# Folding b2 into the output product of a mixture-of-experts block, and loading W2 during attention

## The chip, the cores and the metric
The kernel runs on one core of a Trainium2 chip. The metric is the time of one execution on the device, in microseconds; lower is better. The engines are TensorE (PE in the profile, with its weight loads as PEld), VectorE (DVE), ScalarE (ACT), GpSimd (POOL) and SyncE (SP), which only issues transfers here. Each engine runs its own instructions in order; semaphores order them between engines.

## The reference
Two sequences of 1024 tokens with 128 features go through one layer: attention with 16 heads of 8 features and relative positions, residual and layer norm, then a mixture of eight experts, residual and layer norm. The part that the change touches:
```python
gating = softmax(X @ Wg + bg)                          # 8 experts, the best 2 are used
h = silu((X @ W1[e] + b1[e]) * (X @ W3[e] + b3[e]))    # 128 -> 256
expert_outputs = h @ W2[e] + b2[e]                     # 256 -> 128
mixed = sum over the 2 best e of gating[e] * expert_outputs[e]
x = layernorm(x + mixed @ Wf + bf)                     # 128 -> 128
```

## The kernel before, in words
Three stages follow each other: a prologue, attention (until about 605 us) and the expert stage `ffn`. Each has a block with one program for every engine. The stages share SBUF tensors through `keep`.

In attention a "unit" is a head of a batch, 32 in all. GpSimd's `set_v` (line 757) copies each head's part of `keep["v"]` and counts it in `v_set`; after the 32nd, `keep["v"]` is free. When its loops are through, SP loads W3, W1, their biases, b2 (each expert's row on eight partitions, `b2rep`, 64 partitions in all) and Wf (lines 727 to 734), then waits for the transposed gate weights of batch 0 (`gwTc`, line 735), writes them to HBM and reads them back spread over all partitions (`gate_weights`, line 739).

In `ffn` a "unit" n is a group of 512 tokens g (four), an expert e (eight) and a half c of the 256 hidden features: 64 units, 16 in a group. All eight experts are computed for all tokens, with gate weights of zero for the six that aren't used. Every fp32 operand of the large products is split in a high and a low part, so a product is three matmuls. For unit n:
- TensorE makes h3 and h1 (lines 1525 to 1527, six matmuls of 512 columns, five PSUM banks in turn).
- ScalarE adds b3 (line 1627); VectorE makes hg = (h1 + b1) * h3 (line 1747).
- For each two units, ScalarE takes silu twice: rounded (`h_hi`, line 1599, at the next even unit) and full (`hf`, line 1605, at the next odd one). GpSimd makes `h_lo` = hf - h_hi in two pieces (line 1420).
- TensorE's down product of the expert (`down_entry`, lines 1480 to 1487, six matmuls) goes in one of two PSUM banks; VectorE multiplies it with the gate weights (`weigh`, line 1719) at the next unit and adds it to `acc` (`accumulate`, line 1730) one unit later.

The order of the down products is the list `entries` (lines 1335 to 1339): expert e at unit 16 g + 2 e + 5. Between e = 4 (unit 13) and e = 5 (unit 15) stands an entry for b2, at unit 14: four products of `b2diag` (b2 times a mask that picks a token tile, 64 rows) with the gate weights `gwT`. It needs no `weigh`, but it takes a bank and an `accumulate`. Entry k may start once the bank of entry k - 2 is read (`freed`). `b2diag` is made by GpSimd at the start of `ffn` (line 1426).

Into these loops, at given units, the rest of batch 1 is put: the context and its projection (`CONTEXT_AT`, `PROJECT_AT`), the norm (its root at unit 10 and the scaling at units 12 to 15 on ScalarE), the transposes of its tokens (`TOKENS_AT`, units 15 and 18, into the bank `SIDE`), its gates (units 20 to 31). `final(g)` (units 33, 40, 55) multiplies `acc` of a group with Wf; the last group's is after the loop, with the last expert's part separate (`gated`, line 1585).

W2 is loaded into `keep["v"]` by the first instructions of `ffn`'s SP program, in two halves. VectorE casts and splits them in units 0 to 3 (lines 1753, 1756), in the same program as hg.

Of the kernel before, what the change touches and what calls it, by code (L numbers as in the profile page):

```python
# [13 lines left out]
P = 128  # L14
# [496 lines left out]
def attention(nc, a, scr, keep):  # L511
# [3 lines left out]
    with ctx:  # L515
# [142 lines left out]
        def _(sp):  # L658
# [75 lines left out]
            sp.dma_start(keep["wf"][:], a["L0_ffn_Wf"]).then_inc(keep["wf_in"], 16)  # L734
            sp.wait_ge(keep["gwTc"], 1)
# [527 lines left out]
def ffn(nc, a, scr, keep, out):  # L1263
# [5 lines left out]
    with ctx:  # L1269
# [15 lines left out]
        b2diag = sb("b2diag", [NT * NE, NT, D])  # L1285
        xT = sb("xT2", [P, NT, P])
# [24 lines left out]
        w2_in = [sem(f"w2_in{i}") for i in range(2)]  # L1311
        w2_hi_done, w2_lo_done = sem("w2_hi_done"), sem("w2_lo_done")
        b2_in, wf_in, tm = keep["b2_in"], keep["wf_in"], sem("tm")
        ctxT, ctxT_c, proj, yadd = sem("ctxT"), sem("ctxT_c"), sem("proj"), sem("yadd")
# [21 lines left out]
        for g in range(GROUPS):  # L1336
            for e in (0, 1, 2, 3, 4, NE, 5, 6, 7):
                entries.append((g, e, PER_GROUP * g + (14 if e == NE else 2 * e + DOWN_LAG)))
        ENTRY = {(g, e): k for k, (g, e, _) in enumerate(entries)}

        def weighed(k):

            g, at = k // (NE + 1), k % (NE + 1)
            return NE * g + at + 1 - (at > 5)
# [5 lines left out]
        def adds(k):  # L1350

            return NE * (k // (NE + 1)) + k % (NE + 1)
# [21 lines left out]
        TOKENS_AT = {15: 2, 18: 3}  # L1374
        LOW_M, BIAS_M = {12: 2, 15: 3}, 40
# [13 lines left out]
        def _(sp):  # L1389
            w2v = a["L0_ffn_W2"].rearrange("e (c p) o -> p e c o", p=P)  # L1390
            for i in range(2):
                part = slice(i * NE // 2, (i + 1) * NE // 2)
                sp.dma_start(w2[:, part], w2v[:, part]).then_inc(w2_in[i], 16)

# [19 lines left out]
        def _(pool):  # L1414
# [8 lines left out]
            pool.wait_ge(b2_in, 16 * NE)  # L1423
            pool.wait_ge(tm, 1)
            for i in range(NT):
                nc.gpsimd.tensor_scalar(b2diag[:, i, :], b2rep[:], tile_mask[:, i:i + 1], 0.0, ALU.mult, ALU.add)\
                    .then_inc(bd, 1)
            for m in range(LAST - 1):
                low(m)
                if m in LOW_M:  # L1430
                    g = LOW_M[m]
                    pool.wait_ge(x1T_c, g - HALF_G + 1)
                    i = tile1(g, 0)
                    nc.gpsimd.tensor_tensor(group(x_lo, g), xT[:, i:i + 4, :], group(x_hi, g), ALU.subtract).then_inc(x_lo_rest, 1)
                if m == BIAS_M:
                    pool.wait_ge(x1T, GROUPS - HALF_G)
# [9 lines left out]
        def _(pe):  # L1446
# [13 lines left out]
            def down_entry(k):  # L1460
# [5 lines left out]
                if e == NE:  # L1466

                    pe.wait_ge(bd, NT)
                    for i in range(4):
                        last = nc.tensor.matmul(o[:, i * P:(i + 1) * P], b2diag[:, 4 * (g % HALF_G) + i, :],  # L1470
                                                gwT[g // HALF_G][:], start=True, stop=True)
                else:
                    pe.wait_ge(w2_hi_done, e // (NE // 2) + 1)
                    pe.wait_ge(w2_lo_done, e // (NE // 2) + 1)
                    pair = NE * g + e
                    hi, lo = h_hi[:, pair % PAIRS], h_lo[:, pair % PAIRS]
                    for c in range(2):

                        wait_high(pe, 2 * pair + c)
                        nc.tensor.matmul(o[:], w2_hi[:, e, c, :], hi[:, c, :], start=c == 0, stop=False)  # L1480
                        nc.tensor.matmul(o[:], w2_lo[:, e, c, :], hi[:, c, :], start=False, stop=False)  # L1481
                    for c in range(2):
                        if pair < LAST // 2:
                            pe.wait_ge(lod, 2 * pair + c + 1)
                        else:
# [415 lines left out]
```

## Time and profile before
| | |
|---|---|
| three runs, us | 780.25, 781.84, 781.62; median 781.62 |
| the profiled execution's own time | 782.75 us |
| its span | 781.0 us |
| TensorE's granted clock, mean | 0.972 of full speed |
| busy, us (share of the span) | PE 700.8 (90%), DVE 595.3 (76%), ACT 534.5 (68%), POOL 470.4 (60%) |
| moved | 139.67 MB, of it 135.54 MB through SP's and ScalarE's queue |
| the last 12 of the page's 40 slices (19.5 us each), GB/s | 244 49 53 220 1 0 1 110 108 2 1 54 |

The page gives the busy time of each engine over the whole span. The stages differ, so it is read by stretches; the expert stage begins at 605 us. The slices of traffic show when transfers run: 244 GB/s until about 566 us, little until 605 us, then 220 GB/s. In timelines a matmul's duration includes the drain of the array, so matmuls of a stream overlap: they start 0.233 us apart and are shown with 0.39. The number in brackets is the time that the engine lay idle just before, and what ended it.

### The profile page before, as it was taken

The numbers are of one execution on the slowest core, as the hardware profiler recorded it, in microseconds if no ns is written. First come the engines' busy times: TensorE is split into PE (matmuls) and PEld (weight loads), VectorE is DVE, ScalarE is ACT, GpSimd is POOL, SyncE is SP. The second block draws the span as 40 slices with busy tenths as digits, with TensorE's granted clock in tenths as the row PEclk, the third lists the DMA queues.
The fourth block names the chain that finished last, engine by engine and source line by source line (L and its number), as shares of the span: only waits on it lengthen the run. The fifth ranks groups of instructions, "written<-read, shape, count | busy, mean of one in ns | idle before, by whom it ended". The sixth has DMA issues, their size and how long they took to land. (4 is left out here: it accounts for less than half of the span.)

```text
span 781.0 us, 17209 instructions
## 1 busy us (share of the span) xinstructions
PE 700.8 (90%) x5335; PEld 474.1 (61%) x5398; DVE 595.3 (76%) x1533; ACT 534.5 (68%) x972; POOL 470.4 (60%) x750
## 2 busy tenths in 40 slices
PE   5528599999999999999999999999998799989894
PEld 4216356666666666666666666666554577768683
DVE  4754678888888888888898998878986564766565
ACT  4621367777777777777777777777667587757665
POOL 8556675677657765687556788567410455545653
PEclk9759899999999999999999999999999999999999
DMA  6568878887788777887778777877821700032001
GB/s 195 118 199 248 258 205 248 246 247 221 220 243 241 225 221 237 247 231 228 212 226 251 216 212 217 236 246 217 244 49 53 220 1 0 1 110 108 2 1 54
DMA packets 171976, 139.67 MB, mean 179 GB/s; under 512 B 13360, under 2 KB 158320, under 8 KB 171888
## 3 DMA queue, kind: packets, MB, share of 16 engines
q1 hardware_dynamic: 170192, 135.54, 58.9%
q0 software_dynamic: 1120, 2.90, 1.4%
q8 instruction: 46, 0.75, 0.4%
q14 instruction: 42, 0.34, 0.1%
q10 hardware_dynamic: 576, 0.13, 0.1%
HBM read 97.38 MB, written 40.89 MB: 177 GB/s over the span
## 5 line engine op out<-in xcount | busy, mean ns | idle before, releaser
L1067 ACT ACTIVATE probs<-tps 128x512 f32<-128x512 f32 x500 | 271.7, 597 | 116.8 <-PE tps L911 97.0
L1173 DVE TENSOR_REDUCE st<-nat 128x1 f32<-128x640 f32 (+1 forms) x256 | 218.1, 852 | 0.0
L1169 DVE CUSTOM_DVE_ANT_0 near<-nat,skew 128x384 f32<-128x384 f32 (+1 forms) x256 | 133.1, 520 | 81.2 <-PE nat L870 51.5
L822 POOL TENSOR_SCALAR fix<-cmask,raw 128x128 f32<-128x128 f32 x248 | 88.2, 377 | 155.4 <-ACT raw L1089 155.4
L857 PE MATMUL nat<-kst,qst 126*128 126x192 bf16 (+7 forms) x1056 | 155.4, 270 | 11.1 <-DMA pskew<-skew_ring 7.0
L826 POOL TENSOR_TENSOR raw<-raw,fix 128x1024 f32<-128x1024 f32 x62 | 146.8, 2368 | 5.2
L967 PE MATMUL pv<-probs,vst 128*32 128x512 f32 x1024 | 136.4, 605 | 5.3 <-ACT probs L1067 1.2
L911 PE MATMUL tps<-ident,near 128*128 128x128 f32 x687 | 126.7, 274 | 0.0
L1420 POOL TENSOR_TENSOR h_lo<-hf,h_hi 128x512 fp32r<-128x512 f32 x62 | 79.9, 1307 | 72.6 <-ACT hf L1605 72.6
L904 PE MATMUL tps<-qst,kst 128*128 128x256 bf16 (+3 forms) x437 | 119.1, 296 | 1.9 <-issue 0.3
L857 PEld LDWEIGHTS nat<-kst,qst 126*128 126x128 bf16 x1056 | 79.4, 97 | 62.4 <-issue 31.9
L1089 ACT ACTIVATE raw<-misc 128x512 f32<-128x512 f32 x122 | 73.2, 600 | 36.1 <-PE misc L1012 30.6
L822 POOL TENSOR_SCALAR fix<-pmask,raw 128x128 f32<-128x128 f32 x248 | 86.9, 373 | 0.4 <-issue 0.3
L911 PEld LDWEIGHTS tps<-ident,near 128*128 128x128 f32 x687 | 78.9, 141 | 11.3
L1012 PEld LDWEIGHTS misc<-tab,rawqk 128*128 128x128 bf16 x488 | 32.5, 98 | 69.7 <-issue 58.9
L1747 DVE SCALAR_TENSOR_TENSOR hg<-nat,b,h3b 128x512 f32<-128x512 f32 x52 | 38.9, 749 | 45.2 <-ACT h3b L1627 44.5
L1223 DVE TENSOR_SCALAR near<-near,m_hat 128x384 f32<-128x384 f32 (+1 forms) x192 | 72.5, 421 | 0.1
L862 PE MATMUL nat<-ident,pskew 128*128 128x128 f32 x256 | 70.7, 276 | 0.0
L1012 PE MATMUL misc<-tab,rawqk 128*128 128x128 bf16 x488 | 48.4, 222 | 19.9 <-PEq L84 11.0
L904 PEld LDWEIGHTS tps<-qst,kst 128*128 128x128 bf16 x500 | 48.1, 97 | 14.9 <-ACT probs L1067 10.6
L1627 ACT ACTIVATE h3b<-nat,b 128x512 f32<-128x512 f32 x51 | 34.7, 683 | 32.3 <-PE nat L1527 31.3
L870 PE MATMUL nat<-swap,pskew 128*128 128x128 f32 x192 | 52.2, 272 | 0.0
(299 smaller groups left out, 1090.2 us busy)
## 6 DMA issues: line engine op xcount, KB each, us to landing
skew_ring<-raw SPq DMA_DIRECT2D x64, 512.0 KB, 3.9
skew<-skew_ring SPq DMA_DIRECT2D x32, 1024.0 KB, 6.1
pskew<-skew_ring SPq DMA_DIRECT2D x64, 512.0 KB, 6.3
probs<-gates_by_expert SPq DMA_DIRECT2D x4, 1536.0 KB, 9.1
kst<-kparts SPq DMA_DIRECT2D x32, 96.0 KB
skew_ring<-zeros SPq DMA_DIRECT2D x1, 2048.0 KB
kst<-kparts SPq DMA_DIRECT2D x32, 64.0 KB
raw<-in_L_ffn_W SPq DMA_DIRECT2D x2, 1024.0 KB, 11.2
```

Source lines behind the costliest of these rows:

```text
L822: last = nc.gpsimd.tensor_scalar(fix[:, t, :], mask[:], r[:, kind, t, col:col + 1], 0.0, ALU.mult, ALU.add)
L826: nc.gpsimd.tensor_tensor(r[:, kind], r[:, kind], fix[:], ALU.subtract).then_inc(rel_done, 1)
L857: nc.tensor.matmul(o[:, at:at + c1 - c0], q[0:M_ROW, t * P:(t + 1) * P], k[0:M_ROW, side, c0:c1], start=at // QH not in started, stop=Fals ...
L904: last = nc.tensor.matmul(o[:, c0 - h0:c1 - h0], k[0:T_ROWS, side, kt * P:(kt + 1) * P], q[0:T_ROWS, c0:c1], start=first, stop=False, skip ...
L911: last = nc.tensor.matmul(o[:, c - h0:c - h0 + P], G[:, qt, x0:x0 + P], ident[:], start=first, stop=True, is_transpose=True, skip_group_ch ...
L967: last = nc.tensor.matmul(pv[32 * j:32 * j + 32, :], vst[u % 2][:, 2 * g + j // 2, :], probs[:, 4 * g + j, :], start=g == 0, stop=g == 3)
L1012: last = nc.tensor.matmul(bank[:, i * P:(i + 1) * P], lhs, tab[:, kind, u % H, :], start=True, stop=True)
L1067: nc.scalar.activation(probs[:, n, :], score_bank(g), ACT.Exp, scale=SCALE).then_inc(exp_done, 1)
L1089: nc.scalar.activation(raw[u % 2][:, kind, 4 * half:4 * half + 4, :].rearrange("p t s -> p (t s)"), bank[:], ACT.Copy).then_inc(raw_copied, 1)
L1169: nc.vector.tensor_tensor_reduce(out=near[u % 2][:, t, x0:x1], in0=nat[t % 2][:, 0:hi - lo], in1=skew[u % 2][:, t, x0:x1], scale=1.0, scal ...
L1173: nc.vector.reduce_max(st[:, t, 1:2], nat[t % 2][:, hi - lo:T], AX_X).then_inc(far_done, 1)
L1420: nc.gpsimd.tensor_tensor(h_lo[:, pair % PAIRS, c, :], hf[pair % 2][:, c, :], h_hi[:, pair % PAIRS, c, :], ALU.subtract).then_inc(lod, 1)
```

## The change
W2's two loads move from the start of `ffn`'s SP program into attention's, between Wf's load and the wait for the gate weights, behind a wait for the 32nd `set_v`. In `ffn`, b2's entry leaves `entries`; expert e stays at unit 16 g + 2 e + 5. Instead b2 is multiplied once with Wf: TensorE transposes `b2rep` at unit 9 and multiplies it with Wf at unit 11, ScalarE copies both results, and GpSimd makes `b2diag` from the result, one piece after each `h_lo` piece of units 18 to 25 (the mask is made by VectorE at unit 13). `final` then has, for each of its four tiles, one product of `gwT` with `b2diag` and one of `acc` with Wf, into the same PSUM columns. For the last group the four b2 products stand after the last down product and ahead of those with `acc`. Bookkeeping (`weighed`, `adds`, the counts in waits on `added`) follows.

```diff
+            sp.wait_ge(v_set, UNITS)
+            w2v = a["L0_ffn_W2"].rearrange("e (c p) o -> p e c o", p=P)
+            for i in range(2):
+                part = slice(i * NE // 2, (i + 1) * NE // 2)
+                sp.dma_start(keep["v"][:].rearrange("p (e c) o -> p e c o", c=2)[:, part], w2v[:, part]).then_inc(keep["w2_in"][i], 16)
             sp.wait_ge(keep["gwTc"], 1)
...
-            for e in (0, 1, 2, 3, 4, NE, 5, 6, 7):
-                entries.append((g, e, PER_GROUP * g + (14 if e == NE else 2 * e + DOWN_LAG)))
+            for e in range(NE):
+                entries.append((g, e, PER_GROUP * g + 2 * e + DOWN_LAG))
...
+        B2_AT, DIAG_M = 9, 18
...
-            pool.wait_ge(b2_in, 16 * NE)
-            pool.wait_ge(tm, 1)
-            for i in range(NT):
-                nc.gpsimd.tensor_scalar(b2diag[:, i, :], b2rep[:], tile_mask[:, i:i + 1], 0.0, ALU.mult, ALU.add)\
-                    .then_inc(bd, 1)
             for m in range(LAST - 1):
                 low(m)
...
+                if m == DIAG_M:
+                    pool.wait_ge(b2f_c, 2)
+                    pool.wait_ge(tm, 1)
+                if DIAG_M <= m < DIAG_M + NT:
+                    i = m - DIAG_M
+                    nc.gpsimd.tensor_scalar(b2diag[:, i, :], b2wf[:], tile_mask[:, i:i + 1], 0.0, ALU.mult, ALU.add)\
+                        .then_inc(bd, 1)
...
+            def biases(g, i, bank, first):
+
+                nc.tensor.matmul(ps[bank][:, i * P:(i + 1) * P], gwT[g // HALF_G][:], b2diag[:, 4 * (g % HALF_G) + i, :],
+                                 start=first, stop=False, skip_group_check=True)
             def final(g, bank):
-                pe.wait_ge(added, NE * (g + 1))
-                pe.wait_ge(wf_in, 16)
+                pe.wait_ge(bd, NT)
+                pe.wait_ge(gwTc, g // HALF_G + 1)
+                pe.wait_ge(added, (NE - 1) * (g + 1))
                 for i in range(4):
+                    biases(g, i, bank, True)
                     last = nc.tensor.matmul(ps[bank][:, i * P:(i + 1) * P], acc[:, g, i * P:(i + 1) * P], wf[:],
-                                            start=True, stop=True)
+                                            start=False, stop=True, skip_group_check=True)
...
+                if n == B2_AT:
+                    pe.wait_ge(b2_in, 16 * NE)
+                    pe.wait_ge(yadd, 2)
+                    nc.tensor.transpose(ps[SIDE][:, 0:NT * NE], b2rep[:], ident[0:NT * NE, 0:NT * NE]).then_inc(b2f, 1)
+                if n == B2_AT + 2:
+                    pe.wait_ge(wf_in, 16)
+                    pe.wait_ge(b2f_c, 1)
+                    nc.tensor.matmul(ps[SIDE][0:NT * NE, 0:D], b2T[:], wf[:], start=True, stop=True).then_inc(b2f, 1)
...
             g = GROUPS - 1
-            pe.wait_ge(added, NE * GROUPS - 1)
             pe.wait_ge(hgd, LAST)
             for i in range(4):
+                biases(g, i, LAST_BANKS[i // 2], i % 2 == 0)
+            pe.wait_ge(added, (NE - 1) * GROUPS - 1)
+            for i in range(4):
                 nc.tensor.matmul(ps[LAST_BANKS[i // 2]][:, i * P:(i + 1) * P], acc[:, g, i * P:(i + 1) * P], wf[:],
-                                 start=i % 2 == 0, stop=False, skip_group_check=True)
+                                 start=False, stop=False, skip_group_check=True)
...
+                if n == B2_AT:
+                    act.wait_ge(b2f, 1)
+                    nc.scalar.activation(b2T[:], ps[SIDE][:, 0:NT * NE], ACT.Copy).then_inc(b2f_c, 1)
+                if n == B2_AT + 2:
+                    act.wait_ge(b2f, 2)
+                    nc.scalar.activation(b2wf[:], ps[SIDE][0:NT * NE, 0:D], ACT.Copy).then_inc(b2f_c, 1)
```

## Rows read from the trace of the kernel before
**Rows 1.** Busy us by stretch: PE, PEld, DVE, ACT, POOL; PEclk, DMA share, GB/s
```profile
605.00:614.40 9.40, 3.92 (x20) 3.04 (x20) 2.33 (x4) 2.54 (x4) 2.79 (x8) 0.99 1.05 288
614.40:618.20 3.80, 3.71 (x14) 3.13 (x15) 3.37 (x6) 3.73 (x6) 0.51 (x1) 0.58 1.04 362
...
690.00:770.40 80.40, 74.87 (x335) 59.10 (x333) 50.71 (x97) 54.63 (x71) 44.62 (x41) 1.00 0.14 49
```
**Rows 2.** Of the waits, 605 to 781: total us, times, longest
```profile
PE pf L1480 <- DVE raw L1730: 8.9, 8, 1.5
```
**Rows 3.** The issue queue of SP: start, us, what
```profile
605.19 1.19 SPq L1393 DMA_DIRECT2D v<-in_L_ffn_W  x2
```
**Rows 4.** GpSimd around attention's end: start, us, what, idle before
```profile
578.52 0.24 POOL L764 COPY vst<-v 128x64 f32<-128x64 f32 x1 [14.86 <-PE pv L967]
...
605.67 2.79 POOL L1426 TENSOR_SCALAR b2diag<-b2rep,tile_mask 64x128 f32<-64x128 f32 x8 [24.59 <-DVE tile_mask L1737]
```
**Rows 5.** VectorE at the start of the expert stage
```profile
605.99 0.75 DVE L1747 SCALAR_TENSOR_TENSOR hg<-nat,b,h3b 128x512 f32<-128x512 f32 x1 [0.49 <-ACT h3b L1627]
613.08 0.69 DVE L1753 CAST w_hi<-v 128x1024 fp32r<-128x1024 f32 x1 [6.34 <-DMA v<-in_L_ffn_W]
...
616.14 1.22 DVE L1756 TENSOR_TENSOR w_lo<-v,w_hi 128x1024 fp32r<-128x1024 f32 x1
...
617.93 2.13 DVE L1756 TENSOR_TENSOR w_lo<-v,w_hi 128x1024 fp32r<-128x1024 f32 x1
```
**Rows 6.** TensorE at the start of the expert stage
```profile
608.71 0.60 PE L1449 MATMUL pf<-ident,ctx 128*128 128x128 f32 x4
614.49 0.80 PE L1525 MATMUL nat<-x_hi,tab 128*128 128x512 f32 x1 [5.19 <-DVE hg L1747]
...
621.26 0.50 PE L1487 MATMUL pf<-h_lo,w_hi 128*128 128x512 f32 x1 [0.25 <-POOL h_lo L1420]
```
**Rows 7.** The chain that ended last, a stretch without stalls
```profile
742.49 0.46 PE pf L1487 x2
...
746.69 0.46 PE pf L1487 x2
747.15 0.89 PE pf L1495 x8
```
**Rows 8.** TensorE at the down product of e = 5, group 2
```profile
727.76 0.49 PE L1480 MATMUL pf<-h_hi,w_hi 128*128 128x512 f32 x1 [1.50 <-DVE raw L1730]
```
**Rows 9.** TensorE at the end
```profile
761.94 1.16 PE L1470 MATMUL pf<-gwT,b2diag 64*128 64x128 f32 x8
...
766.19 0.49 PE L1480 MATMUL pf<-h_hi,w_hi 128*128 128x512 f32 x1 [1.50 <-DVE raw L1730]
...
770.44 0.51 PE L1480 MATMUL pf<-h_hi,w_hi 128*128 128x512 f32 x1 [1.18 <-DVE raw L1730]
```
**Rows 10.** ScalarE's copy of the transposed weights of batch 0
```profile
599.24 0.27 ACT L1097 ACTIVATE gwT<-misc 64x128 f32<-64x128 f32 x1 [0.41 <-PE misc L974]
```
**Rows 11.** ScalarE around unit 15
```profile
645.75 0.60 ACT L1638 ACTIVATE x_hi<-pf 128x512 fp32r<-128x512 f32 x1 [0.32 <-PE pf L1449]
```
**Rows 12.** GpSimd around unit 15
```profile
650.42 1.29 POOL L1420 TENSOR_TENSOR h_lo<-hf,h_hi 128x512 fp32r<-128x512 f32 x1
```
**Rows 13.** TensorE around units 15 to 17
```profile
646.86 0.51 PE L1480 MATMUL pf<-h_hi,w_hi 128*128 128x512 f32 x1 [1.16 <-DVE raw L1730]
...
652.03 0.50 PE L1480 MATMUL pf<-h_hi,w_hi 128*128 128x512 f32 x1 [0.70 <-DVE raw L1730]
```
**Rows 14.** VectorE and ScalarE at the end: means, last root
```profile
775.31 0.38 DVE L1689 BATCH_NORM_AGGREGATE mv<-stats 128x2 f32<-128x6 f32 x4
...
776.37 0.28 ACT L1670 ACTIVATE rstd<-mv,epsc 128x4 f32<-128x4 f32 x1
```
**Rows 15.** All of line 1470 (b2's products): duration ns min/median/max, first and last
```profile
L1470 PEld LDWEIGHTS pf<-gwT,b2diag x32: 182/188/188, 642.5 to 762.7; 64*128 64x128 f32 x32
L1470 PE MATMUL pf<-gwT,b2diag x32: 272/272/373, 642.5 to 762.8; 64*128 64x128 f32 x32
```

More of the change, by code:

```diff
@@ L1285, in ffn @@
         b2diag = sb("b2diag", [NT * NE, NT, D])
+        b2T, b2wf = sb("b2T", [P, NT * NE]), sb("b2wf", [NT * NE, D])
         xT = sb("xT2", [P, NT, P])
@@ L1310, in ffn @@
         w_gate, b_up = keep["w_gate"], keep["b_up"]
-        w2_in = [sem(f"w2_in{i}") for i in range(2)]
+        w2_in = keep["w2_in"]
         w2_hi_done, w2_lo_done = sem("w2_hi_done"), sem("w2_lo_done")
         b2_in, wf_in, tm = keep["b2_in"], keep["wf_in"], sem("tm")
+        b2f, b2f_c = sem("b2f"), sem("b2f_c")
         ctxT, ctxT_c, proj, yadd = sem("ctxT"), sem("ctxT_c"), sem("proj"), sem("yadd")
@@ L1350, in adds @@
         def adds(k):
-            return NE * (k // (NE + 1)) + k % (NE + 1)
+            return (NE - 1) * (k // NE) + k % NE
         def wait_high(eng, n):
@@ L1389, in _ @@
         def _(sp):
[L1390 to L1393, printed above, removed]
             gate_weights(sp, scr, keep, 1, g_first[1], g_rest[1])
@@ L1465, in down_entry @@
                 o = ps[DOWN[k % 2]]
[L1466 to L1485, printed above, removed]
-                            pe.wait_ge(lo_last, c + 1)
-                        last = nc.tensor.matmul(o[:], w2_hi[:, e, c, :], lo[:, c, :], start=False, stop=c == 1)
@@ new lines, in down_entry @@
+                pe.wait_ge(w2_hi_done, e // (NE // 2) + 1)
+                pe.wait_ge(w2_lo_done, e // (NE // 2) + 1)
+                pair = NE * g + e
+                hi, lo = h_hi[:, pair % PAIRS], h_lo[:, pair % PAIRS]
+                for c in range(2):
+                    wait_high(pe, 2 * pair + c)
+                    nc.tensor.matmul(o[:], w2_hi[:, e, c, :], hi[:, c, :], start=c == 0, stop=False)
+                    nc.tensor.matmul(o[:], w2_lo[:, e, c, :], hi[:, c, :], start=False, stop=False)
@@ L1488, in down_entry @@
+                for c in range(2):
+                    if pair < LAST // 2:
+                        pe.wait_ge(lod, 2 * pair + c + 1)
+                    else:
+                        pe.wait_ge(lo_last, c + 1)
+                    last = nc.tensor.matmul(o[:], w2_hi[:, e, c, :], lo[:, c, :], start=False, stop=c == 1)
                 last.then_inc(down, 1)
+            def biases(g, i, bank, first):
+                nc.tensor.matmul(ps[bank][:, i * P:(i + 1) * P], gwT[g // HALF_G][:], b2diag[:, 4 * (g % HALF_G) + i, :],
+                                 start=first, stop=False, skip_group_check=True)
@@ L1548, in _ @@
                     if g2 == HALF_G:
-                        pe.wait_ge(yadd, 2)
+                        pe.wait_ge(b2f_c, 2)
                     else:
@@ L1560, in _ @@
                 while k < len(entries) and entries[k][2] == n:
-                    if entries[k][1] == NE:
-                        pe.wait_ge(gwTc, entries[k][0] // HALF_G + 1)
                     down_entry(k)
@@ L1712, in weigh @@
                 v.wait_ge(down, k + 1)
-                if e == NE:
-                    return
                 half, use = g % HALF_G, g // HALF_G + 1
@@ L1769, in _ @@
                     means_of(MEANS_AT[n], 4 * (MEANS_AT[n] - HALF_G + 1), rs)
+                if n == B2_AT + 4:
+                    nc.vector.tensor_reduce(tile_mask[:], ident[0:NT * NE, 0:NT * NE].rearrange("p (e t) -> p t e", e=NE),
+                                            AX_X, ALU.add).then_inc(tm, 1)
                 if n == ROOT_AT + 1:
@@ L1790, in _ @@
             pair, end = LAST // 2, len(entries)
-            accumulate(end - 4)
             weigh(end - 3)
@@ L1870, in build @@
             keep[name] = ctx.enter_context(nc.semaphore(name))
+        keep["w2_in"] = [ctx.enter_context(nc.semaphore(f"w2_in{i}")) for i in range(2)]
         stacks = ExitStack()
```

10 lines of the change are left out of this document (3 added, 7 removed).

## Prediction, made before the result was known
> **What bounds the kernel now.** I read the stretch table first [rows 1]. Attention, up to 605 us, keeps its instructions; only one load is put into it. So the question is the expert stage, 605 to 781. There TensorE is the engine with the least room: from 690 to 770.4 it is busy 74.9 of 80.4 us at the full clock, while ScalarE has 54.6, VectorE 50.7 and GpSimd 44.6. What a change is worth here is TensorE's waiting time that goes, plus or minus the products it gains or loses. Two kinds of waiting stand out. In the first 9.4 us TensorE is busy 3.9 only, and in the 3.8 us after that it runs at 0.58 of its clock [rows 1]. And the list of waits gives 8.9 us in 8 waits of line 1480, the first down product of an expert, for VectorE's line 1730, the addition into acc [rows 2].
>
> **The start: W2's load.** SP issues it at 605.19 [rows 3], first thing in the expert stage, behind 2 MB of gate weights that it issued at the end of attention (line 739). With the change it waits for v_set of the last head. That is GpSimd's copy at 578.52, 0.24 us long [rows 4], so the load is issued at about 578.8. SP has nothing else to do between its b2 and Wf loads and the wait for gwTc, so the new wait holds up nothing. 1 MB at the 288 to 379 GB/s of the stretches [rows 1] is 3 to 4 us; even with the 7.9 us that it now takes from issue to VectorE's cast (605.19 to 613.08) it is there by 587, and it is wanted at 606.7. Its cover is 20 us long. If that were gone, the cost would be the present wait. The first cast starts at 613.08 after 6.34 us idle [rows 5]; without it, it follows hg of unit 0 (605.99 plus 0.75, less some pipelining), at about 606.7. Everything behind it on VectorE, then the silu on ScalarE, then GpSimd's low parts, moves up by 6.4 us. TensorE stands still for 5.19 us between its four transposes (608.71, 0.60 long) and 614.49, and again at 621.26 for a low part [rows 6]. Unit 4 needs hg of unit 1, which would now be there at about 608 (the cast at 606.7 plus 0.69 and hg's 0.75), so the first wait goes whole. The second one, for GpSimd, stays, since that chain moves by 6.4. Bounds: 5.2 (only TensorE's gap) and 6.8 (gap and the slow clock behind it, 3.8 us x 0.42 = 1.6). I take 6.4, the shift of the chain that releases the last of these waits.
>
> The second w_lo takes 2.13 us where the first takes 1.22 [rows 5]: it began while GpSimd had its first h_lo running. The Trainium skill ("SBUF — State Buffer", section "SBUF: two separate sides") says that VectorE with two SBUF inputs and a reading GpSimd share a port pair that is an exclusive lock, the later one waiting in full. By that rule the pair meets again in the new order and the start gives about 6.4; without it the low parts would be out some 0.5 earlier and it would give 6.9. The trace agrees in the one place where they meet.
>
> **The b2 entries go.** A stretch of two units without a stall is 746.69 - 742.49 = 4.20 us (12 up and 6 down products), and four products with Wf are 0.89 [rows 7]. From the e = 5 product of group 2 at 727.76 [rows 8] to that of group 3 at 766.19 [rows 9] there are 38.43 us. The work in it is 8 x 4.20 + 0.89 + 1.1 for b2's products (1.16 with the tail of the last, rows 9) = 35.6. So the stalls of a group cost 2.8 us. They are two: e = 5 comes one unit after b2's entry and needs the bank of e = 4, whose addition VectorE does in that same unit, behind hg; e = 6 needs the bank of b2's entry. With entries at every second unit, a bank's addition is made two units before it is wanted, and two units are 4.20 us. So both waits go, and nothing takes their place if the others keep this pace: the stretch from 690 to 770.4 holds some 16 pairs of units, so that per pair ScalarE needs 54.6/16 = 3.4 us, VectorE 3.2 and GpSimd 2.8 [rows 1]. With the entry itself (1.1), groups 1 and 2 give 3.9 each, 7.8 together. VectorE's four additions of b2 are beside TensorE's work and are worth nothing more.
>
> **Group 0 gives less.** First its added work. Behind unit 9 and unit 11 there is one small TensorE product each (a transpose, 0.1; two passes of 0.11 and a change to them and back of 0.1 each, 0.4; rows 7, 9) and a ScalarE copy. The nearest row is the copy of the 64x128 weights, 0.27 us [rows 10]; the row of 128x512 at 0.60 [rows 11] bounds it from above, and a gain is excluded, as work is added on an engine that is full here. ScalarE runs without a pause from its root at unit 10 to unit 15, where it waits 0.32 us for the transposes of unit 15 [rows 11]. So about 0.4 us of the additions land on the path and 0.3 of it is eaten by that wait. Second, ScalarE, not the stall, sets how soon GpSimd can have the low part of e = 6: it ends at 650.42 + 1.29 = 651.7 [rows 12]. TensorE, now at e = 6's first product at 652.03 and so done with its six at about 653.5 [rows 13], could be done at 651.7 plus one product and restart, 652.0. So of what other groups give, group 0 keeps 1.5 us, additions included (bounds 0 and 3.5, the latter if ScalarE is no obstacle).
>
> **What comes back.** b2's products now stand in the products with Wf: 16 passes instead of 8, at units 33, 40 and 55. They are the same 8 small passes, 1.1 us, with their operands exchanged, plus a change of stationary operand between the 64-row and the 128-row one at each tile. I take 1.2 each, 3.6 for three; the bounds are 1.1 and 1.9 (8 changes of 0.1 us, the delay that a switch to b2's products shows at 761.94, where the pace would have had 761.85, rows 9). The eight b2diag pieces, 2.79 us on GpSimd at 605.67 with nobody waiting [rows 4], go between the low parts of units 18 to 25. There, behind the exponential of the gates (unit 22), TensorE waits for GpSimd: one piece of 0.35 comes between the two low parts that are waited for. 0.4 us (bounds 0 and 1).
>
> **The end.** b2's entry before unit 63 goes (1.1), and the 1.50 us at 766.19 [rows 9]. ScalarE's chain from h3b of unit 63 (one silu, then four half silus) moves up by 1.2, and VectorE's line has one addition less. The last expert's product, at 770.44 after 1.18 us idle [rows 9], comes at about 768.1: 2.3 earlier. Behind it b2's four products for the last group stand ahead of those with acc, so the last products with Wf come 2.3 - 1.1 = 1.2 earlier. ScalarE's last root waits for its own eight activations now (776.37) and for VectorE's means, ended at 775.31 + 0.38 = 775.7 [rows 14]. They become 774.1 and 774.5: the means are late next, and the end moves by 1.8.
>
> **Sum.** 6.4 + 7.8 + 1.5 - 3.6 - 0.4 + 1.8 = 13.5 us. The profiled execution took 782.75, with a span of 781.0; it would be 769.2. The median of the three runs is 781.62, 1.1 below the profiled one, so the forecast is 781.62 - 13.5 = 768.1.
>
> **Rivals.**
> - *ScalarE and GpSimd take over* (0.14). ScalarE has no pause in group 0 from unit 10 on, and a faster TensorE finds it late: group 0 gives nothing (-1.5), the start 1 us less, groups 1 and 2 keep half of a wait each (-1.0 each). 13.5 - 4.5 = 9.0, 772.6. Against it: outside of group 0 and unit 22, ScalarE has 0.8 of 4.20 us free in a pair of units.
> - *The exchange of operands costs its upper bound* (0.12): 0.7 more at three places and 0.8 at the end: 13.5 - 2.9 = 10.6, 771.0.
> - *Group 0 gives all* (0.10): 2.0 more, and the start 0.4 more: 765.7.
> - *The stall of the start only changes its name* (0.04): unit 6's weighing then waits for the gate weights, half of the 6.4 stays, 771.3 to 774.5. Against it: they are issued before W2's load in the same queue, and its first half is there at 613.08, before the weighing of unit 6 would come.
> - *Slower* (0.03): in the folded products no weight load runs ahead of its pass. A load is 0.188 us and a pass 0.272 from start to end [rows 15]; one after the other they make 0.46, and 16 of them 7.4 instead of 2.0. Four times 5.4 is 21.6: 781.62 - 13.5 + 21.6 = 789.7. The change turns slower from (2.0 + 13.5/4)/16 = 0.34 us for a pass. Against it: the pure passes stand at 0.89/8 = 0.11 with a new weight for every one of them [rows 7], so loads do run ahead there. The Trainium skill ("TensorE: Matmul & The Clock Gate", "Step-by-step: what each phase is for") lets a load run ahead only where the row groups don't conflict or the background buffer is the target. By it this rival would need the 64-row and 128-row weights to conflict; no run here shows that they do.
>
> **How the numbers follow.** The forecast has 0.57, its own range 766 to 770.5. The range 764.5 to 773.0 takes in the bounds of group 0 and of the folded products and most of the first four rivals. A measurement of this kernel tells 0.2%, 1.6 us, from no change. Only the last rival is slower; no case sits near no change, and I leave it 0.01: faster 0.96, same 0.01, slower 0.03.
>
> **What would show it.** Right: no wait of w_hi's cast for a transfer; no clock of 0.58 behind it; lines 1480 without a wait for 1730 (now 8.9 us) in groups 1 and 2; 4.20 us for each two units throughout; about 2.0 us for the 16 passes. Wrong: a wait of 1525 or of 1719 in the first 15 us of the stage; waits for h_lo at e = 6 of group 0 far over 1.5 us; passes of the fold apart by more than 0.15.

## The result, and the profile after

| | before | after |
|---|---|---|
| time, us (median, lowest to highest) | 781.73 (780.25 to 782.73) | 774.09 (773.58 to 775.38) |
| ratio, with its 95% interval | 1 | 0.9906 (0.9885 to 0.9927) |
| the profiled execution: time, span | 782.75, 781.0 | 774.55, 772.8 |
| granted TensorE clock, mean | 0.972 | 0.973 |

The change is faster by 7.6 us. The forecast was 13.6 us below the same time, 768.1, and its range ended at 773.0: the sign was right, and the gain was little more than half of what was forecast.

Three parts did what the prediction says of them. First the start. VectorE in the profile after (start, us, what, and in brackets the idle time before it):
```profile
606.90 0.75 DVE L1762 SCALAR_TENSOR_TENSOR hg<-nat,b,h3b 128x512 f32<-128x512 f32 x1 [1.62 <-ACT h3b L1641]
607.57 0.68 DVE L1768 CAST w_hi<-v 128x1024 fp32r<-128x1024 f32 x1
...
611.88 1.22 DVE L1771 TENSOR_TENSOR w_lo<-v,w_hi 128x1024 fp32r<-128x1024 f32 x1
```
The cast follows the first hg without a pause, where it lay idle for 6.34 us before [rows 5]. SP's issues in the same trace:
```profile
579.68 1.01 SPq L739 DMA_DIRECT2D v<-in_L_ffn_W  x2
600.45 0.51 SPq L741 DMA_DIRECT2D gates_by_expert<-gwT  x1
```
The load leaves at 579.68 (578.8 was forecast), and what stands behind it in the queue goes 20.8 us later: nothing is held up. TensorE's waits of the expert stage (what, line and releaser, total us, times, longest) are these:
```profile
PE pf L1484 <- POOL h_lo L1422: 5.5, 6, 1.5
...
PE pf L1477 <- DVE raw L1747: 0.8, 2, 0.6
```
Line 1477 is the former 1480 and line 1747 the former 1730: 8.9 us in 8 waits [rows 2] are 0.8 in 2. The waits for GpSimd's low parts went the other way. Before they were these, so 2.8 us of the 8.1 came back under another name:
```profile
PE pf L1487 <- POOL h_lo L1420: 2.7, 5, 0.7
```
With the start, the stretches stand so (busy us by engine in the order of [rows 1], then PEclk, DMA share, GB/s):
```profile
606.00:616.00 10.00, 9.24 (x47) 7.42 (x48) 8.21 (x11) 8.60 (x12) 3.83 (x3) 1.00 0.85 318
616.00:636.00 20.00, 19.16 (x85) 14.47 (x84) 12.01 (x33) 16.12 (x23) 9.64 (x8) 1.00 0.04 13
690.00:765.00 75.00, 72.99 (x319) 56.95 (x318) 49.38 (x95) 50.71 (x67) 42.19 (x39) 1.00 0.09 29
```
TensorE is busy 9.24 of the first 10 us, at the full clock, where it was 3.92 of 9.4 with 0.58 of the clock behind [rows 1]. From 690 on its idle share goes from 5.5 of 80.4 us to 2.0 of 75.

The fourth part did not. TensorE at the product of group 0 with Wf:
```profile
684.34 0.63 PE L1484 MATMUL pf<-h_lo,w_hi 128*128 128x512 f32 x2
684.90 0.48 PE L1489 MATMUL pf<-b2diag,gwT 64*128 64x128 f32 x2
685.32 0.49 PE L1499 MATMUL pf<-wf,raw 128*128 128x128 f32 x2
685.73 0.49 PE L1489 MATMUL pf<-b2diag,gwT 64*128 64x128 f32 x2
...
687.82 0.49 PE L1499 MATMUL pf<-wf,raw 128*128 128x128 f32 x2
688.06 0.48 PE L1529 MATMUL nat<-x_hi,tab 128*128 128x512 f32 x1
```
Two passes are followed by the next two 0.42 us later, where a pace of 0.11 makes 0.22. The 16 passes take 3.2 us from 684.90 to 688.06, against some 2.0 forecast.

**A table of the whole stage.** The row of a unit's first up product (the one at 688.06 is such a row) gives the unit's start. The differences between the two traces, each counted from its own unit 2 (605.38 before, 606.29 after), say how much has been gained by then. Unit 2 is first in the stage, since units 0 and 1 are made in attention's last products. The other columns are kernels of the next section.

| by unit | after | W2 alone | grouped | 128 rows | b2 left out | best | what lies before it |
|---|---|---|---|---|---|---|---|
| 6 | 6.62 | 6.48 | 6.62 | 6.61 | 6.62 | 6.62 | the start |
| 12 | 5.64 | 6.48 | 5.65 | 5.65 | 5.65 | 5.66 | transpose and product of b2 |
| 18 | 7.90 | 6.49 | 7.93 | 7.94 | 7.94 | 7.95 | e = 4 to 6 of group 0 |
| 28 | 7.57 | 6.51 | 6.05 | 6.06 | 6.06 | 7.98 | b2diag, gates of batch 1 |
| 32 | 10.25 | 6.51 | 8.72 | 8.74 | 8.73 | 10.66 | e = 5 of group 1 |
| 40 | 8.76 | 6.48 | 8.39 | 8.79 | 9.70 | 10.76 | e = 6; Wf with group 0 |
| 41 | 6.32 | 6.47 | 7.10 | 7.90 | 9.69 | 9.90 | Wf with group 1 |
| 55 | 10.33 | 6.47 | 11.12 | 11.91 | 13.71 | 13.90 | e = 5, 6 of group 2 |
| 56 | 7.87 | 6.46 | 9.82 | 11.01 | 13.70 | 13.03 | Wf with group 2 |
| 63 | 9.05 | 6.47 | 11.00 | 12.19 | 14.89 | 14.22 | b2's entry of group 3 gone |

At the last root (776.37 before [rows 14], 768.42 after, shown below) 8.86 us are gained, and 9.14 by the end of the span. The span is only 8.2 shorter, because attention ended 0.9 us later in this execution. The traces of all kernels have unit 2 at 601.3 to 606.3, with attention's instructions the same; in the trace after, the 0.8 us are there at 545 already, before the new load. The step from unit 40 to 41 is the cost of b2 in one product with Wf by itself: 2.44 us.

### The profile page after: what moved, and what is told of

Read it like the earlier page. It is cut to its first block and busy times, and to the rows that moved or that the text cites. A ratio compares the mean times of both kernels' runs of the same rounds, so it can differ in the third digit from the quotient of the medians.

```text
span 772.8 us, 17276 instructions
## 1 busy us (share of the span) xinstructions
PE 712.0 (92%) x5401; PEld 476.5 (62%) x5401; DVE 593.7 (77%) x1529; ACT 535.3 (69%) x974; POOL 471.9 (61%) x750
## 5 line engine op out<-in xcount | busy, mean ns | idle before, releaser
L909 PE MATMUL tps<-qst,kst 128*128 128x256 bf16 (+2 forms) x500 | 138.0, 307 | 0.0
```

Of the source, the lines that this page charges most:

```text
L909: last = nc.tensor.matmul(o[:, c0 - h0:c1 - h0], k[0:T_ROWS, side, kt * P:(kt + 1) * P], q[0:T_ROWS, c0:c1], start=first, stop=False, skip ...
```

## The experiments

**One half at a time.** The first kernel is the one before with W2's load moved; the second is the one after with W2's load back at the start of `ffn`.
```diff
-                sp.dma_start(w2[:, part], w2v[:, part]).then_inc(w2_in[i], 16)
...
+            sp.wait_ge(v_set, UNITS)
+                sp.dma_start(keep["v"][:].rearrange("p (e c) o -> p e c o", c=2)[:, part], w2v[:, part]).then_inc(keep["w2_in"][i], 16)
```


> The kernel before with W2's load moved into attention and nothing else. The unit starts of the changed kernel show 6.6 us won by unit 6. If that is all the load's doing, this kernel is 6.6 us faster than the kernel before, 775.1 against 781.7, and its cast of W2 waits for no transfer. If part of the 6.6 came from GpSimd's b2diag pieces having left the start (they stand there again here, 2.8 us from 606), the gain is 1 us or more smaller. If the load in attention costs something there, expert units start later than 605.4 by the same amount in every kernel that has it, and by nothing in those without it.

774.47 us beside 781.83, ratio 0.991 (0.9876 to 0.9943). In the table it gains 6.48 by unit 6 and keeps that to the end (6.46 to 6.51). GpSimd's b2diag pieces, back at the start here, take at most the 0.14 that separates it from 6.62. Nor does the load cost attention anything: from the last `set_v` copy, behind which it is issued, to unit 2 it takes 26.85 to 26.87 us in each of the fourteen traces, with the early load or without it.

> The changed kernel with W2's load back at the start of the expert stage. Theory: what b2's fold gives (two stalls and an entry a group) is mostly taken back by the products with Wf, 3.35 us each instead of 0.98. From the unit starts of the two traces: +2.4 to +2.6 us in the expert stage from unit 6 to unit 63, less 0.4 to 1 at the end; so 779.5 against 781.7, a gain of 1.5 to 2.5. If the two parts help each other (the fold needs the early load), it gives nothing.

780.84 us (779.69 to 787.37, ten runs), ratio 0.9998 (0.9972 to 1.0024). It was expected at 779.5 and gains 1.0 us beside its neighbours' 781.83, within the noise. So the early load alone gives what the medians show of the whole change, and the b2 half alone nothing that can be measured. Its own trace (an execution of 786.21) shows why that one falls short: the granted clock is 0.50 from 614.4 to 621.2, twice as long as before (614.2 to 617.6), and again for some 3 us at 675.8 and nearly 7 at 771.4. By unit 6 it has lost 1.07 us to the kernel before, and from unit 26 to 28 another 1.54. Whether the other nine executions have this isn't known. By the traces the b2 half is worth 9.05 - 6.47 = 2.6 us at unit 63; the medians, 774.47 and 774.09, don't tell 0.4 from that, since single executions of these kernels spread by 2 to 3 us. What the b2 half gives back is the next question.

**The folded products: how many changes of operand.** All b2 products of a group first, then all with acc: two changes between 64 and 128 rows (in and out) where the change has eight.
```diff
                 for i in range(4):
-                    biases(g, i, bank, True)
+                    biases(g, i, bank, i == 0)
+                for i in range(4):
                     last = nc.tensor.matmul(...
```


> The changed kernel, but in each of the three products with Wf inside the loop all four products of b2 come first, then the four with acc, so that the stationary operand changes between 64 and 128 rows once instead of seven times inside. Theory: each change costs 0.2 us of uncovered weight load; six fewer are 1.2 us a time, 3.6 for three: 3.35 becomes about 2.2 us in the trace and the kernel 770.5. Rival: two products into the same PSUM columns right behind each other have to wait for each other; then it gives as much. Rival: the passes are slower by themselves; then nothing changes, 774.1.

770.12 us, ratio 0.9863 (0.9823 to 0.9903): 4.0 us less than the change.
```profile
681.68 0.63 PE L1484 MATMUL pf<-h_lo,w_hi 128*128 128x512 f32 x2
682.24 1.16 PE L1489 MATMUL pf<-b2diag,gwT 64*128 64x128 f32 x8
683.33 1.16 PE L1500 MATMUL pf<-wf,raw 128*128 128x128 f32 x8
684.24 0.48 PE L1530 MATMUL nat<-x_hi,tab 128*128 128x512 f32 x1
```
The same 16 passes take 2.0 us. From unit 40 to 41 b2 costs 8.39 - 7.10 = 1.29 instead of 2.44: six changes fewer, 1.15 us less, 0.19 each.

**Changes of operand without a change of rows.** If a change costs because the operand is another, zero rows don't help. If it costs because its row count differs, they do. `gwT` and `b2diag` get 128 rows, the lower 64 zero, in the order of the change:
```diff
-        b2diag = sb("b2diag", [NT * NE, NT, D])
+        b2diag = sb("b2diag", [P, NT, D])
...
+            for x in (gwT[0][NT * NE:P, :], gwT[1][NT * NE:P, :], b2diag[NT * NE:P].rearrange("p t d -> p (t d)")):
+                nc.gpsimd.memset(x, 0.0).then_inc(bd, 1)
```


> The changed kernel with the interleaved order kept, but gwT and b2diag filled up to 128 rows with zeros, so that every product of the fold has 128 rows (GpSimd clears the added rows at the start of the stage). If the change between 64 and 128 rows is what costs, 16 passes stand 0.11 apart, about 2.0 us instead of 3.35, and the kernel is 770 to 770.5. If the interleaving or the accumulation into the same columns costs, it stays at 3.35 and 774.1.

767.96 us (767.38 to 768.24), ratio 0.9823 (0.9794 to 0.9852), 2 us below what was expected. The fold accounts for 3 x 1.55 = 4.65 of the 6.1 us to the change; the other 1.5 isn't explained.
```profile
681.97 0.38 PE L1492 MATMUL pf<-b2diag,gwT 128*128 128x128 f32 x2
682.18 0.39 PE L1502 MATMUL pf<-wf,raw 128*128 128x128 f32 x2
682.41 0.39 PE L1492 MATMUL pf<-b2diag,gwT 128*128 128x128 f32 x2
...
683.67 0.48 PE L1532 MATMUL nat<-x_hi,tab 128*128 128x512 f32 x1
```
The alternation remains and its cost is gone: 16 passes in 1.7 us, b2 costs 8.79 - 7.90 = 0.89, which is eight passes of 0.11. So in the fold it is the row count, and a change costs (2.44 - 0.89)/8 = 0.19 us. The weight loads show where it goes. After, and with 128 rows:
```profile
684.90 0.29 PEld L1489 LDWEIGHTS pf<-b2diag,gwT 64*128 64x128 f32 x2 [0.36 <-issue]
685.31 0.30 PEld L1499 LDWEIGHTS pf<-wf,raw 128*128 128x128 f32 x2
685.73 0.29 PEld L1489 LDWEIGHTS pf<-b2diag,gwT 64*128 64x128 f32 x2
```
```profile
682.08 0.30 PEld L1502 LDWEIGHTS pf<-wf,raw 128*128 128x128 f32 x2
682.30 0.30 PEld L1492 LDWEIGHTS pf<-b2diag,gwT 128*128 128x128 f32 x2
```
With 128 rows throughout, a load starts 0.10 us before its pass (682.08 for 682.18). Where the count changes it starts with it (685.31 for 685.32), and the load engine stood idle 0.36 us before the first, without a wait that the profile can name. The price is close to one load's duration, 0.188 us [rows 15]; that it is this load laid bare is a reading of the rows and not shown otherwise.

The row count isn't the only one that matters. The product of b2 with Wf at unit 11 has a stationary operand of 128 rows and 64 columns, between operands of 128 and 128. Its load starts with its pass too:
```profile
628.48 0.19 PEld L1557 LDWEIGHTS pf<-wf,b2T 128*64 128x64 f32 x2 [0.37 <-issue]
628.48 0.43 PE L1557 MATMUL pf<-wf,b2T 128*64 128x128 f32 x2
```
By the starts of units 11 and 12 it costs 0.56 us, 0.34 more than two passes of 0.11, 0.17 for each change. This is one product of one form, and nothing was varied around it.

The Trainium skill ("TensorE: Matmul & The Clock Gate", "Step-by-step: what each phase is for") lets a load run ahead where the row groups don't conflict, or where it goes to the background buffer. The first condition doesn't tell the two cases apart: the 128-row products share all their rows and their loads do run ahead. Whether the second fails at a change of shape, no run here shows. What the runs show is the 0.19 us at each change of the row count.

**The whole price of b2.** The products with b2 are left out of `final` and of the end, so b2 is missing from this kernel's result:
```diff
-                    biases(g, i, bank, True)
...
-                                            start=False, stop=True, skip_group_check=True)
+                                            start=True, stop=True, skip_group_check=True)
```


> The changed kernel without any of b2's products with the gate weights (b2 is left out of the result; b2diag is still made). Theory: the fold costs 3.35 us at each of three products with Wf against 0.98 without it, and 1.1 at the end: 3 x 2.4 + 1.1 = 8.2 us, so 765.9. If the fold's cost were hidden in part elsewhere (waits that come back once it is gone), the gain is smaller than 8; the steady pace of 4.20 us for two units then has to be longer somewhere.

766.17 us beside 781.9, ratio 0.9793 (0.9771 to 0.9815): 7.9 us below the change. Nothing is lost from unit 40 to 41 (9.70, 9.69). By the trace after, b2 costs three times 2.45, 7.35, and 1.1 at the end; in this kernel's own trace 1.5 of it is hidden by a slow clock at unit 28, and more by another behind unit 63 (below).

**One product of 512 columns instead of four.** The four token tiles have the same operand `gwT`; exchanged, they are one product.
```diff
+                nc.tensor.matmul(o, gwT[g // HALF_G][:], b2diag[:, 4 * (g % HALF_G):4 * (g % HALF_G) + 4, :].rearrange("p t d -> p (t d)"),
+                                 start=True, stop=False, skip_group_check=True)
                 for i in range(4):
-                    biases(g, i, bank, True)
```


> The changed kernel with b2's four products of 128 columns in each product with Wf joined to one of 512 columns: gwT stays stationary and b2diag's four tiles are next to each other, so it is the same result. 10 passes instead of 16, one change from 64 to 128 rows inside. Theory (changes of rows cost 0.2 us each): 0.85 to 1.1 for the joined product, 0.9 for the four with acc, 0.3 for two changes: 2.1 to 2.3 us instead of 3.35, the kernel 770 to 771, as when the four are grouped. If a 64-row product is slow by its rows, not by the changes, it stays above 2.7.

770.06 us, ratio 0.9854 (0.9831 to 0.9877).
```profile
679.89 1.12 PE L1498 MATMUL pf<-b2diag,gwT 64*128 64x512 f32 x2
680.95 1.16 PE L1501 MATMUL pf<-wf,raw 128*128 128x128 f32 x8
681.86 0.48 PE L1531 MATMUL nat<-x_hi,tab 128*128 128x512 f32 x1
```
b2 costs 10.01 - 8.76 = 1.25 here (unit 40 to 41 of its trace), as when grouped: two changes of rows remain, and six loads fewer are worth nothing, since they ran ahead.

**b2diag out of the gates' way.** The pieces go behind the low parts 18, 19 and 22 to 27 instead of 18 to 25, so that none stands between the two that TensorE waits for.
```diff
-                if DIAG_M <= m < DIAG_M + NT:
-                    i = m - DIAG_M
+                if m in (18, 19, 22, 23, 24, 25, 26, 27):
+                    i = (18, 19, 22, 23, 24, 25, 26, 27).index(m)
```


> The changed kernel with the b2diag pieces after the low parts 18, 19 and 22 to 27 instead of 18 to 25, so none stands between the two low parts of pair 10, on which TensorE waits at unit 25. Theory: that wait shrinks from 1.08 to 0.73 us and the kernel wins 0.35 us, too little for the timing; the trace shows it. Second theory: in three kernels with the fold TensorE's granted clock was 0.5 for about 3 us right behind this wait, 1.5 us of loss each, and not in the kernel before; if the longer wait is what brings it on, it is gone here and the kernel wins up to 1.8 us more often than not. If the clock falls all the same, the piece was not the cause.

772.43 us (769.25 to 775.21), ratio 0.9873 (0.9836 to 0.991). By unit 26 it has gained 7.95 where the change has 7.56: the piece costs 0.35 to 0.4, as forecast. The medians differ by 1.7, with a spread of 6 us in four executions.

**A slow clock behind a short pause.** At unit 28 the table has two kinds of kernel, 7.6 and 6.06, and neither kind shares the part that was edited. The low parts of e = 2 and 3 of group 1 are waited for there for 0.48 and 1.08 us, as in this trace of the grouped kernel (its two rows, and its stretches with PEclk behind the five engines):
```profile
661.50 0.51 PE L1484 MATMUL pf<-h_lo,w_hi 128*128 128x512 f32 x1 [0.47 <-POOL h_lo L1422]
663.08 0.50 PE L1484 MATMUL pf<-h_lo,w_hi 128*128 128x512 f32 x1 [1.07 <-POOL h_lo L1422]
```
```profile
662.00:664.00 2.00, 0.93 (x4) 0.74 (x4) 1.97 (x5) 1.06 (x2) 2.00 (x3) 0.93 0.00 0
664.00:666.00 2.00, 2.00 (x6) 1.61 (x5) 0.60 (x2) 1.33 (x2) 2.00 (x3) 0.50 0.04 8
666.00:668.00 2.00, 2.00 (x8) 1.53 (x8) 1.89 (x3) 1.07 (x3) 0.58 (x2) 0.72 0.00 0
```
The granted clock is 0.50 for some 3 us, the lower of the two levels, and 1.5 us are lost. To see whether the length of the pause decides it, three kernels were run for a single execution each (the kernel before took 783.67 beside them): the change once more, the moved pieces once more (pause of 0.74), and the change with one operation more on GpSimd ahead of the second low part (pause of 1.43).
```diff
+                if m == 20:
+                    nc.gpsimd.tensor_scalar(spare[:], b2wf[:], tile_mask[:, 0:1], 0.0, ALU.mult, ALU.add)
```


> The changed kernel once more, for a second look at TensorE's clock behind the wait of 1.08 us at unit 25. It stayed at full there in the first trace, but was 0.5 for about 3 us in four of the five other kernels with the same wait, and in none of the four in which that wait is 0.74 us. If the clock there is a matter of chance with this wait, either may come; the time is 773 to 776.

771.16 us, 7.58 gained by unit 28: no slow clock behind a pause of 1.08.

> The kernel with the b2diag pieces away from pair 10, a second look. If the shorter wait (0.74 us) keeps the clock up, it is full from unit 25 to 28 again. One fall here would say that the piece between the low parts is not what brings it on.

771.22 us, 7.93 by unit 28: none behind 0.74.

> The changed kernel with one more GpSimd piece of b2diag's size (into a spare tile) between the two low parts of pair 10. TensorE's wait there grows from 1.08 to 1.45 us. Theory: the longer the pause, the surer the fall of the clock behind it: 0.5 for some 3 us after unit 25. If the clock stays at full here, the length of this pause does not decide it. Unit 26 starts 0.35 us later than in the changed kernel in either case.

774.06 us, 7.25 by unit 28: none behind 1.43 either.
```profile
665.29 0.50 PE L1487 MATMUL pf<-h_lo,w_hi 128*128 128x512 f32 x1 [1.43 <-POOL h_lo L1423]
```
That a longer pause is sure to bring the slow clock is refuted; one execution doesn't tell whether it makes it likelier. Of eight traces with the pause of 1.08, five have it and three, two of the change itself among them, don't; none of five traces with 0.74 has it.

The same thing happens once more behind unit 63, past the end of the table, where TensorE waits 1.17 us for a low part. In this last kernel the pause ends at 758.70:
```profile
760.00:762.00 2.00, 2.00 (x6) 1.48 (x6) 1.09 (x2) 0.00 (x0) 0.00 (x0) 0.53 0.00 0
```
Five of the ten traces with that pause (grouped, 128 rows, b2 left out, b2 alone and this one) have the half clock there, the other five don't. With it the last root of the grouped kernel comes 15.06 us after unit 63, without it that of the change 13.53. The kernel before has a pause of 1.50 at the same place and keeps its full clock, and so does W2 alone. So the length of the pause doesn't decide it; what does stays open. It has no part in the 8.9 us of the profiled pair, since neither trace has it.

**The end.** The last b2 products, 1.1 us, stand behind the last down product. Here they stand ahead of the last two, where TensorE waits anyway.
```diff
-            for rest in range(k, len(entries)):
-                down_entry(rest)
-
             g = GROUPS - 1
             pe.wait_ge(hgd, LAST)
             for i in range(4):
                 biases(g, i, LAST_BANKS[i // 2], i % 2 == 0)
+            for rest in range(k, len(entries)):
+                down_entry(rest)
```


> The changed kernel with the last group's four b2 products ahead of the last two down products instead of behind them. Theory: TensorE waits 1.17 us for a low part and 0.65 for VectorE there, so most of their 1.1 us is hidden: from the start of unit 63 to the first product with gated 9.4 to 9.7 us instead of 10.6. If they only push the down products back, it stays at 10.6.

One execution: 774.22 us. From unit 63 to the first product with `gated` it takes 9.37 us (754.93 to 764.30), the change 10.64 (754.89 to 765.53): 1.27 gained on TensorE, a little more than was expected, of it 0.75 by a wait that shrinks from 1.17 to 0.42. The kernel's end gets only part of it. ScalarE's last rows:
```profile
764.74 3.19 ACT L1687 ACTIVATE raw<-raw,nmr,rstd 128x128 f32<-128x128 f32 x8 [3.36 <-DVE nmr L1751]
767.83 0.28 ACT L1690 ACTIVATE rstd<-mv,epsc 128x4 f32<-128x4 f32 x1
```
The last root now stands behind ScalarE's own eight activations and waits for nobody. It comes 12.90 us after unit 63 where the change has 13.53 (0.63 gained), and the span ends 17.55 after it instead of 17.90 (0.35). This trace has the slow clock at unit 28, so the whole time doesn't show it.

**All together.** 128 rows, one product, the pieces moved, the last products ahead of the last two down products.
```diff
+            for i in range(2):
+                t = 4 * (g % HALF_G) + 2 * i
+                nc.tensor.matmul(ps[LAST_BANKS[i]][:, i * QH // 2:(i + 1) * QH // 2], gwT[g // HALF_G][:],
+                                 b2diag[:, t:t + 2, :].rearrange("p t d -> p (t d)"), start=True, stop=False, skip_group_check=True)
             for rest in range(k, len(entries)):
                 down_entry(rest)
```


> Three edits together: gwT and b2diag filled up to 128 rows, b2's products joined to one of 512 columns, the last group's ones put ahead of the last two down products, where TensorE waits 1.17 and 0.65 us, and the b2diag pieces moved away from pair 10. Theory: 1.8 us instead of 3.35 at three places (4.6), 0.9 at the end, 0.3 to 1.8 at unit 25: 774.1 - 6 = 768, or 766.5 if the clock stays up. If the products at the end only push the last two down products back, that part gives nothing.

765.65 us (765.42 to 765.83) beside 781.9, ratio 0.9787 (0.9773 to 0.9802): faster than both kernels of this case, by 16.2 and 8.4 us, and a little below the lower of the two expected times, 766.5.
```profile
681.22 1.02 PE L1501 MATMUL pf<-b2diag,gwT 128*128 128x512 f32 x2
682.08 1.05 PE L1504 MATMUL pf<-wf,raw 128*128 128x128 f32 x8
682.89 0.48 PE L1534 MATMUL nat<-x_hi,tab 128*128 128x512 f32 x1
```

## Why the prediction was partly right and wrong in its size

The measured terms are the steps of the table's first column; the end is read at the last root.

| step | forecast | measured |
|---|---|---|
| start | +6.4 | 6.62 |
| b2's entries, groups 1 and 2 | +7.8 | 3.66 + 4.02 = 7.7 |
| group 0 | +1.5 | 7.90 - 6.62 = 1.28 |
| three products with Wf | -3.6 | -7.35 |
| b2diag piece | -0.4 | -0.35 |
| end | +1.8 | 8.86 - 7.87 = 0.99 |
| sum | 13.5 | 8.9 |

(The entry of group 1 is 8.76 + 2.45 - 7.57 with a rounding of 0.02; that of group 2 is 10.33 - 6.32; unit 62 stands at 7.87 like unit 56.)

**The start: right**, and so was its cover. The Trainium skill's rule of the exclusive port pair ("SBUF — State Buffer", "SBUF: two separate sides") was weighed there, and w_lo and h_lo did meet again, this time in the other order. The second w_lo runs from 611.88 and takes 1.22 us as the first does, and GpSimd's first low part, begun inside it, takes 2.09 where the next one takes 1.29:
```profile
612.17 2.09 POOL L1422 TENSOR_TENSOR h_lo<-hf,h_hi 128x512 fp32r<-128x512 f32 x1 [30.18 <-ACT hf L1619]
```
That agrees with the rule that the later one waits. The gain of 6.62 lies between the 6.4 with the rule and the 6.9 without it and doesn't decide by itself.

**The b2 entries: right**, 7.7 for 7.8. Both waits went, and the pace of 4.20 for two units holds with nothing in their place. The rival in which ScalarE and GpSimd take over had the right place in group 0 and, as told below, at the end. The row of e = 6 of group 0 is
```profile
646.22 0.50 PE L1484 MATMUL pf<-h_lo,w_hi 128*128 128x512 f32 x1 [1.54 <-POOL h_lo L1422]
```
which is the wait for the low part that the prediction put there, at the 1.5 that it named.

**The folded products: the step that failed**, 3.75 of the 4.6 us. The mechanism was in the prediction (a change between 64 and 128 rows at each tile). Its size was not: the term of 1.2 has 1.1 for eight passes and 0.1 for all eight changes together, and its upper bound of 1.9 has 0.1 for each. It is 0.19 a change, and 2.44 for the fold, above the bound. The 0.1 is the delay ahead of b2's products at 761.94 [rows 9], which is only the first part of the price. The next row of the same trace has the rest:
```profile
763.03 0.49 PE L1525 MATMUL nat<-x_hi,tab 128*128 128x512 f32 x1
```
From 761.94 to there it is 1.09 us, where eight passes of 0.11 are 0.89: 0.20 more lies inside the block and at the change back. So the 1.1 that was taken as the price of eight passes held parts of two changes already, and there was no room in it for the six others. The row of one load, 0.188 us [rows 15], was in hand as well: it stood in the slower rival, as the price of a load that doesn't run ahead. Priced at 8 loads of 0.188, the fold costs 1.1 + 1.5 = 2.6 (a little high, since the 1.1 holds parts of two of them), three of them 4.2 more than forecast, and the time would have been 768.1 + 4.2 = 772.3. (The rival with the upper bound stopped at 771.0, and 0.8 of it stood at the end, where there are two changes and not eight.) The slower rival had the right mechanism for half of the products, those at a change, not for all sixteen. The forecast's own sign of error, passes apart by more than 0.15, is what the profile shows: 0.42 for two.

**The end: 0.8 short.** The last rows of TensorE after:
```profile
760.70 0.50 PE L1484 MATMUL pf<-h_lo,w_hi 128*128 128x512 f32 x1 [1.17 <-POOL h_lo L1422]
761.85 0.50 PE L1477 MATMUL pf<-h_hi,w_hi 128*128 128x512 f32 x1 [0.65 <-DVE raw L1747]
...
763.45 1.16 PE L1489 MATMUL nat<-b2diag,gwT 64*128 64x128 f32 x8
764.53 1.16 PE L1594 MATMUL nat<-wf,raw 128*128 128x128 f32 x8
```
and GpSimd, VectorE and ScalarE beside them:
```profile
757.69 2.96 POOL L1422 TENSOR_TENSOR h_lo<-hf,h_hi 128x512 fp32r<-128x512 f32 x2 [1.65 <-ACT hf L1619]
```
```profile
758.69 0.84 DVE L1813 TENSOR_TENSOR h_lo<-hf,h_hi 128x512 fp32r<-128x512 f32 x1
759.73 1.46 DVE L1813 TENSOR_TENSOR h_lo<-hf,h_hi 128x512 fp32r<-128x512 f32 x1 [0.20 <-ACT hf L1630]
...
768.00 0.38 DVE L1709 BATCH_NORM_AGGREGATE mv<-stats 128x2 f32<-128x6 f32 x4
```
```profile
768.42 0.30 ACT L1690 ACTIVATE rstd<-mv,epsc 128x4 f32<-128x4 f32 x1 [0.53 <-DVE mv L1709]
```
The last root waits for VectorE's means, as forecast. But the forecast moved each engine's line by itself. Now GpSimd's last two low parts and VectorE's two fall together: GpSimd's take 2.96 us (the last pair before took 2.53), VectorE's 0.84 and 1.46, where the same two took 1.28 together in the trace before. So VectorE's addition is later, and TensorE waits for it for another 0.65. This was read from rows and not tried by itself. Moving the b2 products into those waits took 1.27 off TensorE's line and 0.63 off the last root.

**Group 0 and the piece of b2diag** came out within 0.2, the piece as put, group 0 by luck. By unit 12, b2's transpose and its product with Wf have cost 6.62 - 5.64 = 0.98 us on TensorE, where the prediction let 0.4 land on the path and had 0.3 of that eaten by a wait. What came back from the entry and its waits by unit 18 was 7.90 - 5.64 = 2.26, more than the 1.6 that the prediction needed. The two misses nearly cancel.

**The median.** The forecast less the terms that failed is 13.5 - 4.6 = 8.9 us, which would be 772.8 from the median of 781.73. The median after is 774.09. The rest, 1.3 us, isn't explained: in the profiled pair attention ended 0.9 later after than before, but its end moves by 5 us between traces.

## What to carry to other kernels

Before small products are put between large ones, look at the row count of their stationary operand: padding it with zeros to the count of its neighbours cost nothing here and took 0.19 us off at each change. When the price of a change is read from a row, read it to the next row of another kind: here only the first half stood ahead of the block, and the rest was taken for the price of the passes. A step that joins two halves should be measured by halves: here the half with the simple edit gave all the time that the medians can tell, and the elaborate one gave back most of what it had won until its products were put in another form. And time taken off one engine's line near the end is counted at the kernel's last instruction: of 1.27 us on TensorE 0.35 arrived there.

## What the runs showed of the hardware

- Between fp32 products whose stationary operands have 64 and 128 rows a change costs 0.19 us on the average of both ways; with 128 rows throughout, alternating between two operands costs nothing above 0.11 us a pass. An operand of 64 columns between two of 128 costs 0.17 a change, seen at one product.
- A fp32 product of 512 columns in two passes takes as long as four of 128 in eight passes (1.06 and 1.09 us from start to the next).
- The granted clock fell to 0.50 for some 3 us behind pauses of TensorE of 0.48 and 1.08 us in five of eight executions, and behind one of 1.17 in five of ten, at a loss of 1.5 us each time. It did not fall behind one of 1.43 (one execution) or 1.50 (two).
- When VectorE's w_lo and GpSimd's h_lo, both with two inputs from SBUF, met at the start of the stage, the one that began later took 2.13 us instead of 1.22 (w_lo) and 2.09 instead of 1.29 (h_lo).
- Attention, with the same compute instructions, ends anywhere from 601.3 to 606.3 us after the start; a difference of one or two microseconds between two executions is read from a later stage only if each is counted from that stage's start.
